# Projection columns of q and k in (dimension, head) order, stacks read back in 4 KB runs, and maxima rounded by a two-source instruction

## The edit

The columns of each q/k chunk are written by the scaling step in the order (dimension, head) instead of (head, dimension), into a separate tile. So the swapped copy of a chunk is the same columns rotated by 64, and one head-independent layout of the scratch tensor lets each partition of the stack be read as 4 KB in one run. The loads are split: k and the first eight heads of a batch are loaded once two chunks are stored, the other three chunks once those are stored. The cosine and sine table is loaded by eight transfers from ScalarE's queue. The copy of k with its halves exchanged is gone, as is the clearing of partitions 64 to 127 of the stack: the products now read 64 or 66 rows. The rounding of the maxima to fp16 is a `tensor_tensor` maximum of the tile with itself instead of a `tensor_copy`.

```diff
-        tern = sb("tern", [P, DC * (WALL + WV)], BF16)
+        tern = sb("tern", [P, DC * (QKC * QKW + P)], BF16)      # QKW = 128 + 64
...
-        scratch = nc.dram_tensor("qk_scratch", [B, QKC + 1, P, 2, S], FP16, kind="Internal").ap()
+        scratch = nc.dram_tensor("qk_scratch", [B, QKC, 2, P, S], FP16, kind="Internal").ap()
...
-            sp.dma_start(trig[:, :, :], cst[:, P:P + 2 * S]).then_inc(in_trig, 16)
...
-                    if halves % QKC == 0:
-                        sp.wait_ge(scratch_ready, 16 * halves)
-                        for r, a, kc in ((0, 0, QKC - 1), (1, 0, QKC), (2, 1, QKC), (3, 1, QKC - 1)):
-                            dst = qk_stack[DH * r:DH * (r + 1), b, :, :]
-                            src = scratch[b, :, :, a, :].rearrange("c (j d) t -> d (c j) t", d=DH)
-                            sp.dma_start(dst[:, 0:HEADS, :], src[:, 0:HEADS, :]).then_inc(stack_ready[b], 16)
-                            sp.dma_start(dst[:, HEADS:, :], src[:, kc * KV:(kc + 1) * KV, :]).then_inc(stack_ready[b], 16)
+                    part = 0 if c == QKC - 1 else 1 if c == 0 else 2
+                    sp.dma_start(scratch[b, c].rearrange("a p t -> p a t"), qk_halves[b][:, c, :, :]).then_inc(scratch_ready[b][part], 16)
+                    rows = [(r, qk_stack[DH * r:DH * (r + 1), b, :, :]) for r in range(4)]
+                    if c == 0:
+                        sp.wait_ge(scratch_ready[b][0], 16)
+                        for r, dst in rows:
+                            sp.dma_start(dst[:, HEADS:, :].rearrange("d j t -> d (j t)"),
+                                         scratch[b, QKC - 1, r % 2].rearrange("(d j) t -> d (j t)", d=DH)).then_inc(stack_ready[b][0], 16)
+                        sp.wait_ge(scratch_ready[b][1], 16)
+                        for r, dst in rows:
+                            sp.dma_start(dst[:, 0:SET, :].rearrange("d j t -> d (j t)"),
+                                         scratch[b, 0, r // 2].rearrange("(d j) t -> d (j t)", d=DH)).then_inc(stack_ready[b][0], 16)
+                    if c == QKC - 2:
+                        sp.wait_ge(scratch_ready[b][2], 16 * (QKC - 2))
+                        for r, dst in rows:
+                            sp.dma_start(dst[:, SET:HEADS, :].rearrange("d (c j) t -> d c (j t)", j=SET),
+                                         scratch[b, 1:QKC - 1, r // 2].rearrange("c (d j) t -> d c (j t)", d=DH)).then_inc(stack_ready[b][1], 16)
...
-                    if i == (0, 0, 0):
-                        pe.wait_ge(rows_cleared, 1)
-                    if i == (SETS * b, 0, 0):
-                        pe.wait_ge(stack_ready[b], 16 * 8)
+                    if q == 0 and pair == 0 and s % SETS < 2:
+                        pe.wait_ge(stack_ready[b][s % SETS], 16 * (8 if s % SETS == 0 else 4))
...
+            for j in range(SET):
+                act.dma_start(trig[j::SET, :, :].rearrange("d a t -> d (a t)"), cst[0:DH, P:P + 2 * S]).then_inc(in_trig, 16)
...
-                    for n, (a, e) in enumerate(((WQ, WK), (WK, WV), (WV, WALL))):
-                        last = act.activation(w_raw[:, :, a:e], w_raw[:, :, a:e], ACT.Copy, scale=wscale[:, n:n + 1])
-                    last.then_inc(w_scaled, 1)
+                    turned = w_turn.rearrange("p (k c d j) -> p k c j d", k=DC, c=QKC, j=SET)
+                    raw = w_raw[:, :, 0:WV].rearrange("p k (c j d) -> p k c j d", c=QKC, j=SET)
+                    for kc in range(DC):
+                        act.activation(turned[:, kc, 0:QKC - 1, :, :], raw[:, kc, 0:QKC - 1, :, :], ACT.Copy, scale=wscale[:, 0:1])
+                    act.activation(turned[:, :, QKC - 1, :, :], raw[:, :, QKC - 1, :, :], ACT.Copy, scale=wscale[:, 1:2])
+                    act.activation(w_raw[:, :, WV:WALL], w_raw[:, :, WV:WALL], ACT.Copy, scale=wscale[:, 2:3]).then_inc(w_scaled, 1)
...
-                    if c == QKC - 1:
-                        act.activation(qk_halves[b][:, c + 1, 1, :], tmp[:, n % 2, 1, 0:S], ACT.Copy)
...
-                    for b in range(B):
-                        done(pool.memset(qk_stack[4 * DH:P, b, :, :].rearrange("p h t -> p (h t)").bitcast(F32), 0.0))
...
-                    link(dve.tensor_copy(dst[:, :, :, 0, :], src[:, :, :, 1, :]), dve.tensor_copy(dst[:, :, :, 1, :], src[:, :, :, 0, :]))
+                    link(dve.tensor_copy(w_qk[:, :, P:QKW], w_qk[:, :, 0:HALF]))
...
-                    dve.wait_ge(scratch_ready, 16 * QKC * B)
+                    for b in range(B):
+                        for g, count in enumerate((1, 1, QKC - 2)):
+                            dve.wait_ge(scratch_ready[b][g], 16 * count)
...
-                    link(dve.tensor_copy(mhalf[:, q, 0, :], mrow[:, q, 0, :]))
+                    link(dve.tensor_tensor(mhalf[:, q, 0, :], mrow[:, q, 0, :], mrow[:, q, 0, :], ALU.max))
```

More of the change, by code:

```diff
@@ L24 @@
 WALL = (HEADS + 2 * KV) * DH
+HALF = P // 2
+QKW = P + HALF
 SET = 8
@@ L204, in decoder_layer @@
         hT = region_a[:, 0:FC * S].rearrange("p (j t) -> p j t", j=FC)
-        tern = sb("tern", [P, DC * (WALL + WV)], BF16)
-        w_q = tern[:, 0:DC * WALL].rearrange("p (c n) -> p c n", c=DC)
-        w_swap = tern[:, DC * WALL:DC * (WALL + WV)].rearrange("p (c n) -> p c n", c=DC)
+        tern = sb("tern", [P, DC * (QKC * QKW + P)], BF16)
+        w_qk = tern[:, 0:DC * QKC * QKW].rearrange("p (k n) -> p k n", n=QKW)
+        w_v = tern[:, DC * QKC * QKW:DC * (QKC * QKW + P)].rearrange("p (c n) -> p c n", c=DC)
         x2_high, x2_low = (tern[:, n * DC * B * S:(n + 1) * DC * B * S].bitcast(FP16).rearrange("p (c t) -> p c t", c=DC)
@@ L230, in decoder_layer @@
             "p (b c n) -> p b c n", b=B, c=DC)
-        qk_halves = [m.bitcast(FP16).rearrange("p (c a t) -> p c a t", a=2, c=QKC + 1)
-                     for m in (w_up_flat[:, 0:(QKC + 1) * S], region_a[:, FC * 2 * S - (QKC + 1) * S:])]
+        w_turn = w_up_flat[:, 0:DC * QKC * P]
+        qk_halves = [m.bitcast(FP16).rearrange("p (c a t) -> p c a t", a=2, c=QKC)
+                     for m in (w_up_flat[:, 0:QKC * S], region_a[:, FC * 2 * S - QKC * S:])]
         packed = [w_gu[:, m, DC - 1, :].bitcast(I32) for m in range(2)]
@@ L327, in decoder_layer @@
         rowq_ready = sem("rowq_ready")
-        halves_ready, stack_ready = sem("halves_ready"), [sem(f"stack_ready{b}") for b in range(B)]
-        scratch_ready = sem("scratch_ready")
+        halves_ready = sem("halves_ready")
+        scratch_ready = [[sem(f"scratch_ready{b}_{g}") for g in range(3)] for b in range(B)]
+        stack_ready = [[sem(f"stack_ready{b}_{g}") for g in range(2)] for b in range(B)]
         v_cleared, rows_cleared = sem("v_cleared"), sem("rows_cleared")
@@ L455, in _ @@
                     sp.wait_ge(halves_ready, halves)
-                    n = 2 if c == QKC - 1 else 1
-                    sp.dma_start(scratch[b, c:c + n].rearrange("c p a t -> p c (a t)"),
-                                 qk_halves[b][:, c:c + n, :, :].rearrange("p c a t -> p c (a t)")).then_inc(scratch_ready, 16)
-                    if halves % QKC == 0:
-                        sp.wait_ge(scratch_ready, 16 * halves)
-                        for r, a, kc in ((0, 0, QKC - 1), (1, 0, QKC), (2, 1, QKC), (3, 1, QKC - 1)):
-                            dst = qk_stack[DH * r:DH * (r + 1), b, :, :]
-                            src = scratch[b, :, :, a, :].rearrange("c (j d) t -> d (c j) t", d=DH)
-                            sp.dma_start(dst[:, 0:HEADS, :], src[:, 0:HEADS, :]).then_inc(stack_ready[b], 16)
-                            sp.dma_start(dst[:, HEADS:, :], src[:, kc * KV:(kc + 1) * KV, :]).then_inc(stack_ready[b], 16)
+                    part = 0 if c == QKC - 1 else 1 if c == 0 else 2
[15 more added lines that the diff above has]
+                                         scratch[b, 1:QKC - 1, r // 2].rearrange("c (d j) t -> d c (j t)", d=DH)).then_inc(stack_ready[b][1], 16)
                 if kind == "weights":
@@ L530, in _ @@
                     k = ring.fill(pe, bank_free)
-                    for a, w in enumerate((w_q, w_swap)):
+                    for a in range(2):
                         for kc in range(DC):
-                            last = pe.matmul(dve_bank[k][:, a * S:(a + 1) * S], w[:, kc, c * P:(c + 1) * P],
+                            last = pe.matmul(dve_bank[k][:, a * S:(a + 1) * S], w_qk[:, kc * QKC + c, a * HALF:a * HALF + P],
                                              rowT[:, kc, b * S:(b + 1) * S], start=(kc == 0), stop=(kc == DC - 1))
@@ L538, in _ @@
                     for kc in range(DC):
-                        last = pe.matmul(act_bank[:, 0:P], rowT[:, kc, i * P:(i + 1) * P], w_q[:, kc, WV:WALL],
+                        last = pe.matmul(act_bank[:, 0:P], rowT[:, kc, i * P:(i + 1) * P], w_v[:, kc, :],
                                          start=(kc == 0), stop=(kc == DC - 1))
@@ L577, in _ @@
                         h = h0 + 2 * pair + e
```

(26 more changed lines are left out.)

## The program it belongs to

```python
q = _bitlinear(normed, Wq).reshape(b, s, 32, 16).transpose(0, 2, 1, 3)
k = _bitlinear(normed, Wk).reshape(b, s, 8, 16).transpose(0, 2, 1, 3)
q = _rope(q)      # x * cos + concat(-x2, x1) * sin, over the 16 dimensions of a head
k = _rope(k)
qg = q.reshape(b, 8, 4, s, 16)
scores = jnp.einsum('bgrqd,bgkd->bgrqk', qg, k) * scale
attn = jax.nn.softmax(scores, axis=-1)
...
x = _layernorm(x + attention)
x = _layernorm(x + xattn)
x = _layernorm(x + ffn)
```

## Where the time went without the edit

| | before |
|---|---|
| time, median of 2 runs | 331.14 us (330.99 to 331.3) |
| profiled execution: time, span | 331.64 us, 329.9 us |
| busy: TensorE, VectorE, ScalarE, GpSimd | 222.9, 204.7, 158.5, 78.6 us |
| mean granted TensorE clock | 0.912 |
| chain that ended last: TensorE, VectorE, DMA | 44%, 30%, 8% of the span |

### One profiled run, no edit

How to read it: one execution, slowest core, us unless ns; L and a number is a source line. 1 busy time by engine, 2 the same in 40 slices (tenths; PEclk the granted TensorE clock), 3 DMA queues, 4 the chain that set the end, 5 groups by cost and what they waited for, 6 DMA issues and landing times.

```text
span 329.9 us, 3989 instructions
## 1 busy us (share of the span) xinstructions
PE 222.9 (68%) x1322; PEld 124.1 (38%) x1322; DVE 204.7 (62%) x473; ACT 158.5 (48%) x253; POOL 78.6 (24%) x81
## 2 busy tenths in 40 slices
PE   0013664047766675676575749999779989999992
PEld 0013453011222222232222226666556436889440
DVE  0899778389498888988775853445256365333133
ACT  1589645941389794877528435564443202111000
POOL 1159898270044442432011100000001010000000
PEclk9999999555599999999895878999999999999998
DMA  6950658989000000000000000000000000000000
GB/s 217 402 214 0 223 189 93 119 128 89 4 2 2 0 1 2 1 2 1 2 0 1 0 2 2 2 0 3 0 0 2 0 33 2 31 2 0 0 32 32
DMA packets 10931, 15.13 MB, mean 46 GB/s; under 512 B 1440, under 2 KB 8512, under 8 KB 10400
## 3 DMA queue, kind: packets, MB, share of 16 engines
q1 hardware_dynamic: 10912, 14.89, 20.0%
HBM read 12.20 MB, written 2.62 MB: 45 GB/s over the span
## 4 chain that ended last, share of the span: by engine, by line
PE 44%; DVE 30%; DMA 8%; issue 7%; ACT 5%; POOL 2%; SPq 2%; DVEq 0%; POOLq 0%; ACTq 0%
PE dve_bank L700 16%; PE dve_bank L721 6%; PE pv_bank L721 4%; DVE mrow L1152 4%; DMA qk_stack<-qk_scratch 4%; DVE region_a L1176 3%; PE pv_bank L636 3%; PE dve_bank L578 3%; DVE mhalf L1159 3%; DVE stats L976 2%; PE st_bank L608 2%; DMA qk_stack<-maxT 2%; POOL rstd L911 2%; DMA ident<-cst 2%; PE dve_bank L533 2%
## 5 line engine op out<-in xcount | busy, mean ns | idle before, releaser
L700 PE MATMUL dve_bank<-tern,w_gu 128*128 128x256 f16 (+1 forms) x528 | 60.8, 276 | 0.7 <-DVEq L1258 0.5
L1152 DVE TENSOR_REDUCE mrow<-dve_bank 128x2 f32<-128x512 f32 x64 | 43.0, 688 | 22.7 <-PE dve_bank L578 20.7
L700 PEld LDWEIGHTS dve_bank<-tern,w_gu 128*128 128x128 f16 (+1 forms) x528 | 52.7, 102 | 10.5 <-issue 1.5
L911 POOL TENSOR_TENSOR rstd<-mv,small 128x1 f32<-128x1 f32 x16 | 9.2, 577 | 177.5 <-DVE mv L979 177.1
L578 PE MATMUL dve_bank<-qk_stack 128*128 128x256 f16 x128 | 28.4, 321 | 23.7 <-DMA qk_stack<-qk_scratch 8.9
L843 ACT ACTIVATE probs<-st_bank 128x1024 f32<-128x1024 f32 x32 | 32.6, 1018 | 19.5 <-PE st_bank L622 19.3
L918 POOL TENSOR_TENSOR w_gu<-region_a,w_gu 128x512 f16<-128x512 f32 (+1 forms) x24 | 26.7, 1110 | 59.9 <-ACT w_gu L830 59.9
L886 ACT ACTIVATE trig<-dve_bank,small 128x256 f32<-128x256 f32 (+1 forms) x22 | 10.4, 472 | 42.7 <-PE dve_bank L700 42.7
L507 PE MATMUL act_bank<-ident,tmp 128*128 128x128 bf16 x48 | 6.1, 268 | 35.7 <-DVE tmp L1070 25.1
L1254 DVE SCALAR_TENSOR_TENSOR trig<-trig,dve_bank 128x256 f32<-128x256 f32 (+1 forms) x22 | 9.3, 421 | 31.6 <-ACT trig L886 31.3
L578 PEld LDWEIGHTS dve_bank<-qk_stack 128*128 128x128 f16 x128 | 10.4, 104 | 42.1 <-DVE mrow L1152 18.2
(11 more groups left out here) (164 smaller groups left out, 383.0 us busy)
## 6 DMA issues: line engine op xcount, KB each, us to landing
w_gu<-ctx SPq DMA_DIRECT2D x2, 1024.0 KB, 11.1
qk_stack<-qk_scratch SPq DMA_DIRECT2D x8, 256.0 KB, 8.7
region_a<-wT SPq DMA_DIRECT2D x1, 1536.0 KB, 9.0
state<-x SPq DMA_DIRECT2D x2, 512.0 KB, 6.7
region_a<-woT SPq DMA_DIRECT2D x1, 1024.0 KB, 12.0
out<-state SPq DMA_DIRECT2D x4, 256.0 KB, 2.0
packed_down<-qd SPq DMA_DIRECT2D x1, 768.0 KB, 7.8
w_gu<-qg SPq DMA_DIRECT2D x1, 688.0 KB, 5.2
```

The costliest lines, as they stand in the source:

```text
L700: last = pe.matmul(dve_bank[k][0:w, m * S:(m + 1) * S], lhs, rhs[:, c, tokens], start=(c == 0 and n == 0), stop=(c == DC - 1 and n == 2))
L1152: dve.tensor_reduce(mrow[:, q, 0, 2 * pair:2 * pair + 2], dve_bank[k][:, :].rearrange("p (e k) -> p e k", e=2), AX.X, ALU.max).then_inc(ba ...
```

## A guess before measuring

Where the change acts, transfers were taken as the limit, not any engine. Sum: 331.1 - 6.4 (earlier stack) - 2.4 - 4.2 (rounding) = 318.1 us; predicted 318 us, range 311 to 324.5 us.

## Measured

Change in run time: +2.1%.

| | before | after |
|---|---|---|
| time, median | 332.74 us (10 runs) | 340.67 us (11 runs) |
| ratio | | 1.0206, 95% interval 1.0165 to 1.0247 |
| profiled execution: time, span | 331.64 us, 329.9 us | 344.52 us, 342.7 us |
| busy: TensorE, VectorE, ScalarE, GpSimd | 222.9, 204.7, 158.5, 78.6 us | 251.1, 211.8, 161.4, 68.8 us |
| mean granted TensorE clock | 0.912 | 0.850 |

The kernel became 2.1% slower. The granted clock was 0.848 to 0.867 in all executions after.

The account below looks back on a forecast made before the run.

Parts of the forecast that it names:

- the gain forecast for the rounding: Rounding of the maxima on VectorE: 2.4 us from the first maximum and 4.2 us of the other 7.4 us.
- The earlier stack: First batch's stack loads: ready before VectorE is free, so the first reduction starts about 6.4 us earlier, all on the path.
- The row of maxima: Its 6.86 us transfer in the chain: second batch's loads come earlier, but VectorE's reductions fill most of that time; counted nothing.
- 0.2 us each from a two-source maximum: Rounding of the maxima: long copies wait for GpSimd; a two-source maximum was expected to take 0.2 us each.
- The named way to be slower: Transfer queue: extra waits hold second batch's stores and row of maxima past 85 us, losing 8 us more; slower: chance 0.03.

## Afterwards

### Why the prediction was wrong

**The main cause: TensorE's clock, which the sum did not contain.** The change also cut the score products from 128 rows of the stack to 64 and 66, since it no longer clears the unused rows. The forecast priced the start of the score products and the rounding of the maxima, and took every TensorE duration as it was; that is the step that failed. The mean granted clock fell from 0.912 to 0.850, and from 88 to 96 us TensorE was busy all the time at 1.2 GHz, where it had risen to 2.4 GHz before. With 128 rows put back alone the changed kernel took 326.38 us against 333.9 us before (ratio 0.9792) at a clock of 0.915, and the kernel before with 64 and 66 rows alone took 344.46 us (1.0325) at 0.854. So the rows cost a factor of about 1.0206 / 0.9792 = 1.042, some 14 us, by the first of these, and about 11 us by the second; everything else in the change together makes the kernel 2.1% faster (1.2 to 3.0%). All but two of the rows put back hold zeros, so the results of the products are the same; why such rows hold the clock up stays open. The forecast was 13.0 us faster and the kernel came out about 7 us slower. Of these 20 us the rows explain 11 to 14 us, and 6.6 us are the gain forecast for the rounding, which did not come.

The Trainium skill, "TensorE: Matmul & The Clock Gate", Part 1, says that the gate follows how busy TensorE has been and that steady work releases it. By that alone the changed kernel, busy 8.00 of 8.00 us from 88 to 96 us, should have run at 2.4 GHz; the trace shows 0.50, so here the measurement decides. The same page of the Trainium skill, "Why this matters for your kernels", says that a product over 32 rows takes the time of one over 128. At the same clock this case agrees: at 1.00 a pair of 66 rows took 0.60 us and a pair of 128 rows 0.59 us. Fewer rows save nothing in the product itself, and the clock is lost beside it.

**The earlier stack: the mechanism right, the term of 6.4 us a little too large.** The forecast let the first reduction of scores to maxima start as soon as VectorE is free, and it does; but it moved from 67.31 us to 62.71 us, by 4.6 us, as VectorE's work before it ended at 62.6 us instead of 60.9. Part of that comes from the start: the sum over the first weights on ScalarE, which waits for their transfer, began at 12.64 us instead of 11.70, and the first projection at 36.80 us instead of 35.87. The other part is TensorE again. Of the groups of eight projection products the third took 1.04 us before, and the third and fourth 1.91 and 1.60 us after; VectorE waited 1.68 us for the third. First the line of before, then those of after:

```profile
40.28 1.04 PE L533 MATMUL dve_bank<-rowT,tern 128*128 128x256 bf16 x8
...
41.99 1.91 PE L543 MATMUL dve_bank<-rowT,tern 128*128 128x256 bf16 x8
...
44.12 1.60 PE L543 MATMUL dve_bank<-rowT,tern 128*128 128x256 bf16 x8
```

In the three versions of the changed kernel with all or half of the 128 rows put back, which have the same projections, the third group took 1.04 us and the first reduction came at 61.63, 61.55 and 61.00 us, 5.7 to 6.3 us earlier than before. So the new projections alone do not bring the slow groups; what kept them slow in the profiled execution after is not shown. Whether the eight transfers of the table, now issued at the start, hold the weights' transfer back was not tried.

**The row of maxima: counted as nothing, and nothing came, but by luck.** From the first reduction to the first product for the exponentials it took 18.0 us before (67.31 to 85.33) and 18.0 us after (62.71 to 80.75). The forecast's reason was that VectorE's lead of reductions fills most of the time of the transfer. Before, they left a gap: they ended at 80.26 + 2.68 = 82.94 us, and TensorE waited 2.33 us more for the transfer. Lines of the kernel before:

```profile
72.83 0.88 DVE L1001 TENSOR_SCALAR nibbles<-w_gu,shift 128x512 int32<-128x512 int32 x2
...
80.26 2.68 DVE L1152 TENSOR_REDUCE mrow<-dve_bank 128x2 f32<-128x512 f32 x4
...
85.33 1.04 PE L622 MATMUL st_bank<-qk_stack 128*128 128x512 f16 x2 [2.33 <-DMA qk_stack<-maxT]
```

The earlier transfer took this wait away, but VectorE's own work in the stretch grew by as much: the first two unpackings took 4.23 us instead of 0.88, and the first two roundings together 0.9 us less.

**The rounding: the step "0.2 us each from a two-source maximum", worth 2.4 us for the first and 4.2 us for the others, failed outright.** The long copies were read rightly as VectorE waiting for GpSimd, but nothing in the trace said that a two-source instruction would not wait. It said the opposite. Two of the two-source subtractions behind the copies, L1160 of the kernel before, took 1.01 and 1.02 us in its chain, though alone they take 0.17 us:

```profile
118.97 1.01 DVE mhalf L1160
...
128.21 1.02 DVE mhalf L1160
```

Each ended within 0.03 us of the end of a GpSimd instruction that had begun before it (118.75 + 1.20 = 119.95 us and 128.05 + 1.15 = 129.20 us). The 16 maxima took 8.6 us in the changed kernel, the longest 1.68 us, and in the kernel before with this line alone 10.1 us instead of 10.0, with a time that did not move (1.0032). The first maximum did fall to 0.17 us in the changed kernel, but it ran at 65.42 us, ahead of the GpSimd instruction of 65.79 us, which then met the unpacking instead. So neither the 2.4 us nor the 4.2 us is there to be won by this line. The Trainium skill, "SBUF — State Buffer", "Who interferes with whom", says that a VectorE instruction with two inputs in SBUF contends with a GpSimd instruction that reads SBUF; the trace agrees, with 1.68 us for a tile of 128 x 8 that takes 0.17 us alone.

**The named way to be slower was the wrong one.** The forecast's way to lose, to about 335 us, was that the transfer queue's waits hold the row of maxima up past 85 us. The queue issued that row at 75.42 us, where the kernel before did at 77.59 us. The 335 us does not follow from its terms either: with the 6.4 us kept, 331.1 - 6.4 + 8 = 332.7 us. The forecast said slower with a chance of 0.03, from looking at the instructions that the change moves and not at the shape of the products it rewrites.

### What to carry to other kernels

When an edit changes the rows of a matrix product, its own duration is not the whole price: look at the granted clock of the stretch, and compare it over windows where TensorE is busy all the time. Zero rows that cost a clearing off the path can be worth keeping; here they were worth 11 to 14 us. Before replacing an instruction that waits for another engine, find one of the new kind in the trace that starts while that engine works, and see whether it waits too.

### What the runs showed that was not expected

- With products over 64 and 66 rows in its list TensorE stayed at 1.2 GHz through 8 us of unbroken work; with the same products over 128 rows it was at 2.4 GHz (0.50 against 1.00 from 88 to 96 us in the two versions of the changed kernel). Whether the rows of the loaded or of the streamed operand count was not separated, as both shrank together.
- The effect is graded: in the profiled executions with 128 rows in either half of the score products the clock was 0.891, between 0.850 and 0.915, and the rest from the first product for the exponentials 251.6 and 251.5 us, between 262.0 and 245.2. One of ten executions with the exponentials alone reached 0.92, so the halves are less sharply apart from the whole than these figures look.
- In the first stretch the granted clock of the profile does not go with the products: from 36 to 46 us it reads 1.00 in the kernel after, while groups of eight equal products took 1.87, 1.91, 1.91 and 1.60 us there and 1.04 us from 46 us on. The means of all kernels here contain that stretch.
- Which VectorE instruction meets GpSimd shifts with the rows: the 16 unpackings of 512 columns of the gate and up weights took 8.2 us before, 16.3 us after, 14.1 us in the kernel before with fewer rows alone, and 11.4 us in the changed kernel with 128 rows. How much of the loss goes through them and how much through the products themselves was not separated. Nor was a row count between 66 and 128 tried.
